# Moving the value mixing, the gating and the experts' sums from VectorE to GpSimd and ScalarE in a four-batch transformer kernel

## The edit

POOL takes over the value mixing (four passes for each of four halves), the product of the gated units and the sum of the experts' outputs. ACT, after each silu, also copies the up half from PSUM to the SBUF tile that POOL multiplies in place, and it writes each expert's output, scaled by the router's weight, to one of two SBUF tiles that POOL adds to the residual. PE gets a bank back when ACT has read it. DVE keeps the rest. The tables of semaphore counts follow, and all four strings of `ORDER` are new (left out here).

```diff
+                self.Y = [self.XB, self.XH]
@@ SyncE: the store
-                sp.wait_ge(*dve_out.at(i, "out"))
+                sp.wait_ge(*pool_side.at(i, "sum"))
@@ POOL, sixth block
             def s3(n):
                 yield from rstd(n, 5)
+                for s in range(TILES):
+                    for half in range(2):
+                        heads = slice(4 * half, 4 * half + 4)
+                        yield
+                        if half == 0:
+                            pool.wait_ge(*dve_out.at(n, "wv"))
+                        tiny(n, "vmix", lambda: pool.tensor_tensor(
+                            pr, t.XG[:, s, 0:XV].rearrange("p (e k) -> p e k", e=E2X).unsqueeze(2).to_broadcast([P, E2X, 4, DH2]),
+                            t.wv[:, s, heads, :].rearrange("p h e -> p e h").unsqueeze(3).to_broadcast([P, E2X, 4, DH2]),
+                            ALU.mult))
+                        yield
+                        tiny(n, "vmix", lambda: pool.tensor_tensor(t.prod[:, 0:512], t.prod[:, 0:512], t.prod[:, 512:1024],
+                                                                   ALU.add))
+                        yield
+                        tiny(n, "vmix", lambda: pool.tensor_tensor(t.prod[:, 0:256], t.prod[:, 0:256], t.prod[:, 256:512],
+                                                                   ALU.add))
+                        tiny(n, "vmix", lambda: pool.tensor_tensor(w.V[:, s, 256 * half:256 * half + 256], t.prod[:, 0:256],
+                                                                   t.prod[:, 1024:1280], ALU.add))
@@ POOL, eighth block
+                for kind, u in SLOTS:
+                    if kind == "up":
+                        m = CHUNKS[u % 3][1]
+                        yield
+                        pool.wait_ge(*act_out.at(n, "silu", 2 * u + 2))
+                        pool.tensor_tensor(w.HT[u % 6][0:m, :], w.HT[u % 6][0:m, :], w.SG[u % 2][0:m, :],
+                                           ALU.mult).then_inc(*pool_out.mark(n, "h"))
+                    else:
+                        yield
+                        pool.wait_ge(*act_side.at(n, "yw", 2 * u + 2))
+                        if u:
+                            pool.wait_ge(*pool_side.at(n, "sum", u))
+                        pool.tensor_tensor(w.X, w.X, w.Y[u % 2][:, :, :], ALU.add).then_inc(*pool_side.mark(n, "sum"))
@@ ACT, eighth block
+                    if kind == "down":
+                        yield
+                        act.wait_ge(*pe_side.at(n, "y", u + 1))
+                        act.wait_ge(*dve_side.at(n, "wte"))
+                        if u >= 2:
+                            act.wait_ge(*pool_side.at(n, "sum", u - 1))
+                        for s in range(TILES):
+                            act.activation(w.Y[u % 2][:, s, :], slot_bank(n, "down", u)[:, s * D:(s + 1) * D], ACT.Copy,
+                                           scale=w.wte[:, s, u:u + 1]).then_inc(*act_side.mark(n, "yw"))
+                        continue
...
                     act.activation(w.SG[u % 2][0:m, :], slot_bank(n, "up", u)[0:m, 0:256],
                                    ACT.Silu).then_inc(*act_out.mark(n, "silu"))
+                    if u >= 4 and u % 3 == 1:
+                        act.wait_ge(*pe_side.at(n, "y", u // 3))
+                    copy(w.HT[u % 6][0:m, :], slot_bank(n, "up", u)[0:m, 256:512]).then_inc(*act_out.mark(n, "silu"))
@@ DVE: mix_values, the product of the units and add_expert are gone
-                    yield from mix_values(s, g)
...
-                        dve.tensor_tensor(w.HT[u % 6][0:m, :], w.SG[u % 2][0:m, :], slot_bank(n, "up", u)[0:m, 256:512],
-                                          ALU.mult).then_inc(*dve_out.mark(n, "h"))
...
-                    else:
-                        yield from add_expert(u)
@@ PE: slot_free and down_product
-                    pe.wait_ge(*dve_out.at(n, "h", k + 1))
+                    pe.wait_ge(*act_out.at(n, "silu", 2 * k + 2))
                 else:
-                    pe.wait_ge(*dve_side.at(n, "y_used", k + 1))
+                    pe.wait_ge(*act_side.at(n, "yw", 2 * k + 2))
...
-                    pe.wait_ge(*dve_out.at(n, "h", u + 1))
+                    pe.wait_ge(*pool_out.at(n, "h", u + 1))
```

More of the change, by code:

```diff
@@ L57 @@
 ORDER = {
[L58 to L71, removed]
+    "pool": ("33121P00P200P010110110312312230031122011111301000110011000231101000032332203322233122122333323222023"
+            "330023020000100000000020111011110003110110101113011110001P100110201222111113221222213233213333222232"
+            "3332222322333232333233333223333323222323"),
@@ new lines @@
+    "act": ("P3PPPPPPPPPP0PP120PP00PP0PPPP1PP0PPPP11PPPP011000110013023002111010313013122102100003111311322111112"
+            "0330010011010021220032101032123320123023131213010333320222032133332222003233223232032302300230211323"
+            "0213011212100310000000020020000100000011211310111112010101011111232310110200231100121033203222123121"
+            "11321112232233223233312322332233322332322322332333223333323333323222323"),
+    "dve": ("313P12PPPPPPPP2001PPPP30P0PPP00PPP0PPPPPPP2PP100110PP1P00PPP0011P100011011P01PP101321313120320230133"
+            "1212333302122132132301113220120000210012102313021323213001113013120320020333222302011032323200302132"
+            "11301200210223022131232312321223333323222233333"),
@@ new lines @@
+    "pe": ("1PPPPPPPPPPPP0PPPP0PP01PPPP0PPP0PPPPPP0PPPPP1001PPPPP10PPPP00P1PPP1100001110002313310120231111001002"
+            "3001313231102102101323301111103322231112102230331100011001220220102131020332123202132323313122033130"
+            "1013131022200013302231232300203232323230200323020302311002131230102101321012100210221300303030020020"
+            "0100000000210211123113121111020110011111213130310203202012103121023012322233122132131131122322332233"
+            "21323322332323232332332223232332323333233332333222323"),
@@ L85 @@
            ("xT5", 1), ("gate", 1), ("tanh", 1), ("qf", 1), ("kf", 1), ("unit_exp", 2 * H2), ("mixT", 1),
-           ("xT6", 1), ("exp3", 2), ("probsT3", 2), ("valuesT3", 1), ("headsT3", 1), ("xT7", 1), ("r_exp", 2), ("silu", UNITS)]
-ACT_SIDE = [("unitsT", 4)]
+           ("xT6", 1), ("exp3", 2), ("probsT3", 2), ("valuesT3", 1), ("headsT3", 1), ("xT7", 1), ("r_exp", 2), ("silu", 2 * UNITS)]
+ACT_SIDE = [("unitsT", 4), ("yw", 2 * E3)]
+POOL_SIDE = [("sum", E3)]
 DVE_OUT = [("var0", 2), ("xh0", 2), ("shift0", 2), ("norm0", 2), ("var1", 2), ("xh1", 2), ("quant1", 1), ("hid", 2),
@@ L91 @@
            ("sx_neg", 1), ("x2", 2),
[L92 to L95, removed]
+           ("var5", 2), ("xh5", 2), ("wv", 1), ("unit_max", 4), ("mix", 2), ("x3", 1),
+           ("var6", 2), ("xh6", 2), ("q3", 1), ("shift3", 2), ("heads3", 2), ("x4", 1), ("var7", 2), ("xh7", 2), ("r_neg", 1)]
+DVE_SIDE = [("wte", 1)]
 POOL_OUT = [("rs0", 2), ("xb0", 1), ("rs1", 2), ("rms1", 4), ("xb1", 1), ("rms2", 4), ("rs2", 2), ("xb2", 1), ("rs3", 2),
-            ("xb3", 1), ("rs4", 2), ("rs5", 2), ("rs6", 2), ("rs7", 2)]
+            ("xb3", 1), ("rs4", 2), ("rs5", 2), ("vmix", 16), ("rs6", 2), ("rs7", 2), ("h", UNITS)]
 def chain(s1, s2, s3, s4, n):
@@ L266, in build @@
         dve_out, dve_side = Line("dve_out", DVE_OUT), Line("dve_side", DVE_SIDE)
-        pool_out = Line("pool_out", POOL_OUT)
+        pool_out, pool_side = Line("pool_out", POOL_OUT), Line("pool_side", POOL_SIDE)
         dve_seq = [sem(f"dve_seq{n}") for n in range(B)]
@@ L469, in s3 @@
             def s3(n):
+                w = batches[n]
+                t = w.slot
                 yield from rstd(n, 5)
+                pr = t.prod.rearrange("p (e h k) -> p e h k", e=E2X, k=DH2)
+                for s in range(TILES):
[16 more added lines that the diff above has]
+                                                                   t.prod[:, 1024:1280], ALU.add))
             def s4(n):
@@ L651, in s4 @@
                                    accum_out=w.rmx[:, s, 2:3]).then_inc(*act_out.mark(n, "r_exp"))
-                for u in range(UNITS):
+                for kind, u in SLOTS:
+                    if kind == "down":
[8 more added lines that the diff above has]
+                        continue
                     m = CHUNKS[u % 3][1]
@@ L656, in s4 @@
                     if u >= 2:
-                        act.wait_ge(*dve_out.at(n, "h", u - 1))
+                        act.wait_ge(*pool_out.at(n, "h", u - 1))
                     act.activation(w.SG[u % 2][0:m, :], slot_bank(n, "up", u)[0:m, 0:256],
                                    ACT.Silu).then_inc(*act_out.mark(n, "silu"))
+                    if u >= 4 and u % 3 == 1:
+                        act.wait_ge(*pe_side.at(n, "y", u // 3))
+                    copy(w.HT[u % 6][0:m, :], slot_bank(n, "up", u)[0:m, 256:512]).then_inc(*act_out.mark(n, "silu"))
             weave("act", ORDER["act"], {"P": prep(), **{str(n): chain(s1, s2, s3, s4, n) for n in range(B)}})
@@ L1057, in s3 @@
```

(20 more changed lines are left out.)

## What the kernel has to compute

```python
# sixth block: 8 heads of 64, 5 experts, 2 of them chosen for each head and token
gl_v = x @ Ws
wv = topk_mask(gl_v, 2) * sigmoid(gl_v)
xv = einsum('btd,edk->btek', x, Wv)
v = einsum('bthe,btek->bhtk', wv, xv)                 # the mixing of the values
probs = softmax(einsum('bhid,bhjd->bhij', q * scale, k))
attn = einsum('bhij,bhjd->bihd', probs, v)
out = einsum('bthe,bthk,ekd->btd', mask_o, attn, Wo)

# eighth block: 8 experts with 352 units, 2 chosen for each token, all 8 computed
g = einsum('th,eih->tei', x, gate_w)
u = einsum('th,eih->tei', x, up_w)
h = silu(g) * u                                       # the gated units
y = einsum('tei,ehi,te->th', h, down_w, w_te)         # the experts' outputs and their sum
```

## Baseline

| What | Value |
|---|---|
| time, three runs | 506.55 us median (503.73 to 506.95) |
| the profiled execution: its own time / its span | 510.19 us / 508.4 us |
| busy: PE / PE weight loads / DVE | 438.8 us (86%) / 338.4 us (67%) / 403.5 us (79%) |
| busy: ACT / POOL | 231.0 us (45%) / 67.9 us (13%) |
| mean granted TensorE clock | 0.926 of full |
| PE busy from 60 to 360 us, sum of five windows of 60 us | 241.3 of 300 us |
| chain that ended last, by engine | PE 61%, DVE 28%, ACT 6%, issue 4%, DMA 1% |
| DVE, later passes of the value mixing (L1075, L1077, L1079) | 11.1 + 6.8 + 6.8 us |
| ACT silu (L658), 96 of them | 34.2 us, mean 381 ns |
| ACT copy of 128x256 (L486) | mean 380 ns |

### Its profile

The page is one execution under the profiler, slowest core; times in us unless marked ns, Lnnn a source line. Parts: engine busy times, 40 slices in busy tenths (PEclk is TensorE's granted clock), DMA queues, the critical chain, the costliest instruction groups (busy, mean ns, idle before and its releaser), DMA issues.

```text
span 508.4 us, 7711 instructions
## 1 busy us (share of the span) xinstructions
PE 438.8 (86%) x2801; PEld 338.4 (67%) x2804; DVE 403.5 (79%) x985; ACT 231.0 (45%) x482; POOL 67.9 (13%) x135
## 2 busy tenths in 40 slices
PE   5998994798766888799689776799999999999997
PEld 4585881335545545578467664478788878888886
DVE  5687999798998699999969978999799774754443
ACT  3215432324464448686344535574714476442221
POOL 5400023131423420220101001000000000000000
PEclk9967995759998799999769969999999999999999
DMA  8700005400000000000000000000000000000000
GB/s 305 244 1 1 0 2 229 113 1 0 1 2 0 0 1 2 0 1 2 1 0 1 1 0 1 1 1 1 0 2 1 0 1 2 11 1 12 1 1 21
DMA packets 7829, 12.30 MB, mean 24 GB/s; under 512 B 640, under 2 KB 6208, under 8 KB 7664
## 3 DMA queue, kind: packets, MB, share of 16 engines
q1 hardware_dynamic: 7696, 11.75, 6.9%
q0 software_dynamic: 96, 0.07, 0.1%
HBM read 11.29 MB, written 0.52 MB: 23 GB/s over the span
## 4 chain that ended last, share of the span: by engine, by line
PE 61%; DVE 28%; ACT 6%; issue 4%; DMA 1%; POOL 0%; DVEq 0%; ACTq 0%
PE ps L1565 15%; PE ps L1578 8%; PE ps L1528 3%; PE ps L1330 3%; PE ps L1378 3%; PE ps L1512 2%; DVE prod L1105 2%; PE ps L1518 2%; DVE prod L1071 2%; DVE st L867 2%; PE ps L1249 2%; PE ps L1499 2%; DVE mx L890 2%; PE ps L1599 1%; PE ps L1438 1%
## 5 line engine op out<-in xcount | busy, mean ns | idle before, releaser
L1565 PE MATMUL ps<-XT,gu_sb 128*128 128x256 f32 (+1 forms) x384 | 92.2, 384 | 1.3 <-DVE MV L1195 1.3
L1565 PEld LDWEIGHTS ps<-XT,gu_sb 128*128 128x128 f32 (+1 forms) x384 | 65.4, 181 | 17.5 <-DVE MV L1195 3.1
L658 ACT ACTIVATE MV<-ps 128x256 f32<-128x256 f32 (+1 forms) x96 | 34.2, 381 | 85.0 <-PE ps L1565 84.4
L1195 DVE TENSOR_TENSOR MV<-MV,ps 128x256 f32<-128x256 f32 (+1 forms) x96 | 38.0, 415 | 31.6 <-ACT MV L658 21.8
L486 ACT ACTIVATE MV<-ps 128x1024 f32<-128x1024 f32 (+3 forms) x46 | 31.0, 685 | 38.9 <-PE ps L1535 8.0
L1578 PE MATMUL ps<-dn_sb,MV 128*128 128x128 f32 (+1 forms) x384 | 47.9, 276 | 0.0
L1578 PEld LDWEIGHTS ps<-dn_sb,MV 128*128 128x128 f32 (+1 forms) x384 | 46.5, 191 | 1.9 <-DVE MV L1195 0.8
L414 POOL TENSOR_SCALAR ve<-mv 128x2 f32<-128x2 f32 x32 | 7.2, 223 | 268.4 <-DVE mv L870 268.2
L890 DVE TENSOR_REDUCE mx<-ps 128x16 f32<-128x1024 f32 x24 | 29.2, 1218 | 10.0 <-PE ps L1380 4.4
L626 ACT ACTIVATE EF<-ps,nmf 128x256 f32<-128x256 f32 x64 | 29.4, 471 | 15.9 <-DVE nmf L1087 15.8
L486 ACT ACTIVATE EF<-ps 128x1024 f32<-128x1024 f32 (+2 forms) x24 | 23.3, 972 | 27.1 <-PE ps L1518 10.5
(11 more groups left out here) (264 smaller groups left out, 887.7 us busy)
## 6 DMA issues: line engine op xcount, KB each, us to landing
gu_sb<-in_gateup SPq DMA_DIRECT2D x1, 2816.0 KB, 9.8
gu_sb<-in_wa SPq DMA_DIRECT2D x3, 512.0 KB, 8.2
dn_sb<-in_down SPq DMA_DIRECT2D x2, 512.0 KB, 12.1
we_sb<-in_we SPq DMA_DIRECT2D x1, 716.0 KB, 12.4
gu_sb<-in_wa SPq DMA_DIRECT2D x1, 640.0 KB, 4.0
wc_sb<-in_wc SPq DMA_DIRECT2D x1, 640.0 KB, 10.6
rows_sb<-in_rows SPq DMA_DIRECT2D x1, 576.0 KB, 7.4
xall<-in_x SPq DMA_DIRECT2D x1, 512.0 KB, 6.2
```

Source lines behind the costliest of these rows:

```text
L658: act.activation(w.SG[u % 2][0:m, :], slot_bank(n, "up", u)[0:m, 0:256], ACT.Silu).then_inc(*act_out.mark(n, "silu"))
L1195: dve.tensor_tensor(w.HT[u % 6][0:m, :], w.SG[u % 2][0:m, :], slot_bank(n, "up", u)[0:m, 256:512], ALU.mult).then_inc(*dve_out.mark(n, "h"))
L1565: mm = pe.matmul(slot_bank(n, "up", u)[0:m, 256 * k:256 * k + 256], gu_sb[:, k, e * I3 + i0:e * I3 + i0 + m], batches[n].XT[:, :, :].rearr ...
```

## Measured

Run time went up by 5.5%.

The changed kernel takes 533.63 us (median, 530.9 to 537.77 in four runs) against 506.75 us for the kernel before (503.73 to 510.06): a ratio of 1.0546, 95% interval 1.049 to 1.0602. It is slower by 5.5%. All ratios in this document leave out executions that took over 1.5% longer than the fastest of the same kernel, most of which show a lower granted clock.

What follows compares the result with a forecast made beforehand. The prediction took PE and DVE to bound the kernel together. 23 us of recovered PE idle time and 3 us from a better clock, less 4 us of costs, gave -22 us: 485 us, range 467 to 505.

Steps and rivals of the forecast that it cites:

- 40% of PE's 58.7 idle us: From 60 to 360 us: 40% of PE's idle time was to be recovered, 23 us.
- a part of 4 us for waits: Cost on the path: the last expert's longer chain through ACT and POOL and waits in POOL's order, 4 us.
- The 106 us taken from DVE: DVE was to lose 38.0 + 23.7 + 19.3 us and the later mixing passes, 24.7 us: about 106 of 403.5 us.
- The row maxima of the scores: On the path: the maxima would no longer queue behind the mixing; no separate size was given.
- The clock, counted on for 3 us: A better granted clock was to save 3 us more.
- The costs of the moved passes: On POOL, 1280 columns 2.3 us, 512 1122 ns, 256 730 ns; POOL about 240 us, ACT about 290 us.
- the experts stay bound by PE: Experts: per chunk of units PE needs about 1.3 us, ACT and POOL about 1.0 us each.
- The other side: POOL's 1280-column or other passes beside busy DVE cost about twice, PE waits: about 520 us; slower by over 1%, chance 0.12.

## Afterwards

### Why the prediction was wrong

**The forecast and the result.** The prediction said 485 us in a range of 467 to 505 us, with 0.12 for slower. The change took the kernel from 506.75 to 533.63 us.

**The main cause.** The order in which the engines take the four batches' steps was new as well, and its first 220 us cost most of the time, before any of the moved work runs. PE's busy time multiplied by the granted clock is its work in microseconds at full clock; over the whole program it is the same in both, 407.7 and 407.6 us. By 220 us the changed kernel had done 132.0 us of it, the kernel before 156.2 us: 24.2 us of the 27.6 us between the two profiled spans. The first moved instruction came at 220.87 us. With that front alone put into the kernel before, and no work moved, the kernel took 543.34 us (a ratio of 1.0617), and at 220 us it was 22.5 us of such work behind the kernel before. With the old front put back into the changed kernel, the ratio fell from 1.0546 to 1.0133 by its four shortest runs, and to 1.029 by the medians of all eleven. So the front is the main cause; how much of the rest is the new back's and how much the seam's is open. The 24.2 us are also one execution's: with the same front and the moved POOL passes cut to a few columns, the lag at 220 us was 18.0 us.

**What in the front.** The largest part that was traced is that POOL's two partition reductions no longer followed each other. The second stood between two layer norms: 0.37 us of work with 5.88 us lost ahead of it and 6.85 us behind it, for which DVE waited 10.44 us and PE 12.6 us, where PE's wait had been 7.1 us before. With the two put together again the changed kernel took 523.26 us, 10.4 us less. The rest of the front's loss is not traced to one place. By the stretches, 11.6 us of full-clock work were lost from 60 to 120 us, where the split pair lies, and 15.0 us from 180 to 218 us, where PE was 26.90 us busy at clock 0.60, between the levels of 1.2 and 2.4 GHz; the kernel before was 31.06 us busy at 1.00. From 120 to 180 us the changed kernel made up 1.5 us. With the pair together, the later stretch ran 31.91 us busy at 0.80, so a part of its loss followed from the earlier one.

**The step that failed.** The prediction took 40% of PE's 58.7 idle us between 60 and 360 us as recovered, 23 us, and priced the new order only as a part of 4 us for waits. It read the diff as a move of work with its order adapted, and gave the four new strings no term of their own. And half of the idle time it counted on holds none of the moved work: in the kernel before, the first mixing pass starts at 190.9 us, and 30.0 of the 58.7 idle us lie between 60 and 190 us. The 106 us taken from DVE could give nothing back there except through the order. In place of 23 us recovered, the front lost 24.2 us and the rest recovered nothing. Two further terms failed with it. The row maxima of the scores, which were to stop queueing behind the mixing, waited for PE in its place: DVE was idle 29.2 us ahead of them, against 10.0 us before. The clock, counted on for 3 us, fell from a mean of 0.926 to 0.881 in the profiled executions.

**What the relief of DVE brought.** Nothing that shows. From 220 to 360 us DVE's busy time fell from 126.24 to 97.97 us, while PE's stayed at 116.78 and 117.66 us of 140 at clocks of 0.91 and 0.89. DVE's freed time became waiting. The waits of DVE in the changed kernel, from 220 to 360 us:

```profile
DVE nmf L1118 <- PE ps L1517: 12.6, 7, 6.4
DVE rc L961 <- PE ps L1353: 9.0, 2, 7.4
DVE mx L941 <- PE ps L1446: 5.4, 3, 2.0
```

In the kernel before, the first of these had been 1.9 us, and the second was absent. A likely reading, which no run tests alone, is that the waits of PE belong to chains that also pass through PE and ACT, and a shorter share of DVE does not shorten the others. The relief and the cost of POOL's passes are also mixed here: with those passes cut to a few columns the kernel made up 3.0 us of PE work on the kernel before from 220 to 360 us, where the changed kernel lost 1.7 us.

**The costs of the moved passes.** These were sized well, but for the 512 columns: 2372 ns for 1280 columns (2.3 us estimated), 1274 ns for 512 (1122 ns taken, 14% too low), 741 ns for 256 (730 ns), POOL at 240.7 us (about 240) and ACT at 271.6 us (at most 290). That the experts stay bound by PE held too: from 420 to 480 us PE was 59.81 us busy of 60 at clock 1.00. What was missed is that POOL's passes lengthen DVE's. DVE should have kept about 298 us and took 322.4 us. With the moved POOL passes cut to a few columns it took 302.8 us, and the kernel took 524.34 us, 9.3 us less. Between the profiled executions of these two, 6.0 us lie behind the first moved instruction; 7.8 us lie ahead of it, where the two programs are the same, and are spread between executions.

**The other side.** The way to a slower kernel that the prediction named was POOL passes of twice the row's length, near 520 us. They weren't: the widest pass took 2372 ns against an estimate of 2.3 us. The time of 533.63 us lies beyond that way too. It did name POOL's fixed order as the place where PE would be made to wait, and that is where 10.4 us went, but this was luck: it was by a reduction that the change had not moved between engines.

### What to carry to other kernels

When a diff moves work and also reorders the program, price the two apart: find the time of the first moved instruction, and see how far the program has come by then. A part of it that holds nothing moved can only change through the order. Read a fixed order for instructions that are dear to enter and leave, as the reductions were here, and keep them together where their engine has time. Count a move from DVE to POOL as also lengthening some of what DVE keeps. And don't expect one order to serve both divisions of the work: the moved work in the old order was 7.2% slower than the kernel before, and the old work in the new order 17.8%.

### What the hardware showed that was not expected

**Around a partition reduction POOL was idle for 6 to 7 us on each side.** In the changed kernel the idle time ahead of the second one was 5.88 us and behind it 6.85 us, put down to issue and not to a semaphore. In the three other traces where it stands alone, the time ahead was 5.90 to 6.44 us. Behind a reduction that other work follows at once, it was 6.80 to 7.49 us in all traces. Directly behind another reduction it was 0.93 us, and that was a wait for DVE. The Trainium skill, GPSIMD Engine Reference, section 2.1 Instruction dispatch, says that the first call of a freshly loaded kernel pays a code load of about 6 us that no instruction in the profile shows. The trace agrees in size and in that nothing is shown there, with 5.88 us ahead. That the gap is this load, and that the 6.85 us behind are another one on the way back to plain instructions, no run here shows.

**Some of DVE's instructions take longer beside POOL's passes.** In the changed kernel DVE's normalisation (a tensor_scalar with both sides in SBUF) took 314 ns at least, 342 ns in the median and 1418 ns at most (1076 ns at most in the kernel before); with the moved work in the old order the longest was 2532 ns; with POOL's passes cut short the longest was 494 ns. The four products with both inputs in SBUF that write QT (128x256) took 4.7 us together in the changed kernel and 1.7 us with the passes cut short. The multiplication that reads PSUM (128x1280) stayed between 1457 and 1493 ns beside the same POOL. The lines of L929, first in the changed kernel, then with the moved work in the old order:

```profile
L929 DVE TENSOR_SCALAR XH<-xall,mv,rs x64: 314/342/1418, 14.6 to 471.8; 128x128 f32<-128x128 f32 x64
```

```profile
L929 DVE TENSOR_SCALAR XH<-xall,mv,rs x64: 314/342/2532, 14.7 to 458.6; 128x128 f32<-128x128 f32 x64
```

(lowest, median and highest ns, then first and last start). The Trainium skill, SBUF — State Buffer, section Who interferes with whom, says that a DVE instruction in a mode of two ports, or one with two inputs in SBUF beside a GpSimd instruction that reads SBUF, contends with GpSimd for a shared pair of ports, and that whoever issues first has the pair for its whole instruction while the other is blocked. The traces agree: the normalisation's longest, 2532 ns, is of the order of POOL's 2.37 us pass and its own 0.31 us, and the multiplication with one of its inputs in PSUM stayed as it was.
